# A graph layer whose one-row edges go through a table of events instead of the group solver

## The diff under test

An edge that writes one row r replaces it by a x row r + b x row 255. Such edges leave the solver. Every row write is an event; a histogram finds the 16-edge block of each event; the blocks are gathered; in 68 chunks of 128, events are ranked within their row and put by a one-hot matmul into a table of 64 places a row; scans along the table give two scalars (a, b) at each place. Only edges coupling two rows become solver slots, 126 a group, with their factors scaled by the table; `flush` applies what is left at the end. If there are too many events or coupling edges, more than 64 events in a row, or an edge that couples row 255 with a lower one (`bad`), the solver loops over all edges, 252 a pass. The softmax steps of TensorE, a loop before, are written out.

```diff
-    CAP = P - 1
+    CAP = P - 2
     G = 4
+    RAW = G * CAP // 2
+    RAWS = (NE + RAW - 1) // RAW
+    BK = 16
+    NCH = 68
+    NB4 = 4
+    CB = NCH // NB4
+    KR = P // 2
...
+            def gather_events(b):
+                for c in range(b * CB, (b + 1) * CB):
+                    nc.gpsimd.indirect_dma_start(
+                        out=events[:, c, :], out_offset=None, in_=rec_d.rearrange("(b l) r -> b (l r)", l=BK),
+                        in_offset=bass.IndirectOffsetOnAxis(ap=block_of[:, c:c + 1], axis=0)).then_inc(S[f"ev{b}"], 16)
...
+            gather_blocks()
             pool.wait_ge(S["rec_out"], 48)
+            pool.wait_ge(S["edge_dve"], BLOCKS)
+            gather_events(0)
+            gather_pairs()
+            gather_events(1)
             fields(0)
+            gather_events(2)
             gather_steps(1)
+            gather_events(3)
...
+            def onehot_rows(c):            # ScalarE
+                if c % CB == 0:
+                    act.wait_ge(S["words_ok"], c // CB + 1)
+                if c >= 4:
+                    act.wait_ge(S["T_psum"], c - 3)
+                nc.scalar.activation(onehot[:, c % 4, :], col0[:, :], ACT.Abs, bias=not_t[:, c:c + 1]).then_inc(S["abs_own"], 1)
+                act.wait_ge(S["abs_own"], c + 1)
+                nc.scalar.activation(onehot[:, c % 4, :], onehot[:, c % 4, :], ACT.Relu, bias=1.0, scale=-1.0).then_inc(S["onehot_ok"], 1)
+            def carry_counts(j):
+                act.wait_ge(S["base_next"], j + 1)
+                nc.scalar.activation(base_sum, bank[5][:, 0:D], ACT.Copy).then_inc(S["base_ok"], 1)
+            for c in range(NCH):
+                onehot_rows(c)
+                if c % 2 and c >= 3:
+                    carry_counts((c - 3) // 2)
...
+            def pick_words(b):             # VectorE
+                dve.wait_ge(S[f"ev{b}"], 16 * CB)
...
+            def rank_rows(c):
+                dve.wait_ge(S["cnt_psum"], c + 1)
+                STT(counts_out[:, c % 2, :], bank[2 + c % 2][:, 0:D], 1.0, onehot[:, c % 4, :], ALU.mult, ALU.mult, accum_out=rank[:, c:c + 1]).then_inc(S["rank_own"], 1)
+            def place_events(c):
+                dve.wait_ge(S["rank_own"], c + 1)
+                if c >= 4:
+                    dve.wait_ge(S["T_psum"], c - 3)
+                TS(placed[:, c % 4, 0:KR], col0[:, 0:KR], rank[:, c:c + 1], a_of[:, c:c + 1], ALU.is_equal, ALU.mult)
+                TS(placed[:, c % 4, KR:2 * KR], col0[:, 0:KR], rank[:, c:c + 1], b_of[:, c:c + 1], ALU.is_equal, ALU.mult).then_inc(S["placed_ok"], 1)
...
+                TS(n_groups_i[:, :], bad[0:1, 7:8], float(RAWS), 1.0, ALU.mult, ALU.add).then_inc(S["ngroups"], 1)
...
+            pick_words(0)
+            mix_step(NG12 - 1)
+            pick_words(1)
+            mix_step(NG12)
+            weighted_sum(NG12)
+            for b in range(NB4):
+                tabulate(b)                # rank_rows(c), place_events(c - 1)
+                if b + 2 < NB4:
+                    pick_words(b + 2)
+            place_events(NCH - 1)
+            build_composites()             # scans, look-up of (a, b), the number of passes
+            own_reads(0)
             other_part(0)
-            mix_step(NG12)
             build_L(0)
...
+            def count_rows(c):             # TensorE
+                pe.wait_ge(S["onehot_ok"], c + 1)
+                if c >= 2:
+                    pe.wait_ge(S["rank_own"], c - 1)
+                    if c % 2 == 0:
+                        pe.wait_ge(S["base_ok"], c // 2)
...
+                mm(into, trib[:, :], ones_of[1], start=(c == 0), stop=True).then_inc(S["cnt_psum"], 1)
+            def put_events(c):
+                pe.wait_ge(S["placed_ok"], c + 1)
+                for kb in range(KB):
+                    last = mm(bank[kb][:, 0:TW], onehot[:, c % 4, kb * P:(kb + 1) * P], placed[:, c % 4, 0:TW], start=(c == 0), stop=(c == NCH - 1))
+                last.then_inc(S["T_psum"], 1)
+            for c in range(NCH):
+                count_rows(c)
+                if c >= 2:
+                    put_events(c - 2)
```

More of the change, by code:

```diff
@@ L117, in gnn_layer @@
         stats = prep(NT, 6)
+        ends_f, ends_hi, ends_lo = [prep(PB, parts=EP) for _ in range(3)]
+        slots, counted, upsum = [prep(NCH) for _ in range(3)]
+        block_of = prep(NCH, dt=U32)
+        part_turn, turn = lo_f, hi_f
+        sine, cosine = lo_f, hi_f
+        events = R3[:, 0:NCH * BK * REC].rearrange("p (c w) -> p c w", c=NCH)
+        assert NCH * BK * REC <= 9 * EL + EL * REC
         w1s = R3[:, 0:NX * KB * H].rearrange("p (e k h) -> p e k h", e=NX, k=KB)
         w2s = R3[:, NX * KB * H:].rearrange("p (e k d) -> p e k d", e=NX, k=H // P)
+        early_rows = Carve(R1)
+        ends = early_rows(NB)
+        junk = early_rows(G, NB, dt=BF16)
+        rows = early_rows(G, BL)
         chunk = Carve(R1)
-        ends = chunk(NB)
-        junk = chunk(G, NB, dt=BF16)
-        rows = chunk(G, BL)
+        turned_rows = chunk(KB, G * P)
+        words = chunk(NCH, NW)
+        t_of, not_t, a_of, b_of, rank = [chunk(NCH) for _ in range(5)]
+        is_pair, second, valid, ahead_by, key_of, span = [chunk(NCH) for _ in range(6)]
+        assert chunk.at <= early_rows.at
+        chunk.at = early_rows.at
         recs = chunk(G, REC)
@@ L129, in gnn_layer @@
         pos = chunk(2, G)
-        cur = chunk(5, G)
+        cur = chunk(6, G)
         idx = chunk(2, G, dt=U32)
@@ L135, in gnn_layer @@
         assert chunk.at <= 3 * 4 * D
-        slotmask = chunk(G, P)
+        slotmask = chunk(P)
         hits = chunk(2 * G, P)
         seenat = chunk(2 * G, P, dt=BF16)
+        at_parts = chunk.at
         othpart = chunk(G, P)
@@ L142, in gnn_layer @@
         Wc = chunk(G, P)
+        picked = R1[:, at_parts:at_parts + CB * NW * BK].rearrange("p (c w l) -> p c w l", c=CB, w=NW)
+        assert CB * NW * BK <= 4 * G * P
         Jt = chunk(G, P)
+        at_both = chunk.at
         Both = chunk(G, D)
+        onehot = R1[:, at_both:at_both + 4 * D].rearrange("p (b r) -> p b r", b=4)
         Bmat = chunk(G, D)
@@ L147, in gnn_layer @@
         STm = chunk(G, D)
+        at_gt = chunk.at
         GT = chunk(G, KB * P)
         Vs = chunk(D)
+        scratch = Carve(R1)
+        scratch.at = at_gt
+        counts_out = R1[:, at_gt:at_gt + 2 * D].rearrange("p (b r) -> p b r", b=2)
+        past_it = scratch(CB, BK + 1)
+        mask = scratch(CB, BK)
+        placed = scratch(4, TW + 1)
+        base_sum = scratch(D, dt=BF16)
+        assert scratch.at <= chunk.at
         ident2 = chunk(P)
         col0b = chunk(D, dt=BF16)
+        table = Carve(R1)
+        table.at = at_parts
+        Tab = table(KB, TW)
+        Tc, Tm, Tb = [table(KB, KR) for _ in range(3)]
+        hist3 = table(KB, 3, KR + 1)
+        eqk = table(2, KR)
+        got = table(2, 2, KR)
+        assert table.at <= at_parts + 4 * G * P
         soft = Carve(R4)
@@ L160, in gnn_layer @@
         turned0 = soft(KB, D)
+        swapper = bn[:, 0, 0:P]
+        gam_row = wqT[0:1, 0, 0:P]
+        later = turned0[:, 0, 0:P // 2].bitcast(BF16)
         late = Carve(R4)
@@ L192, in gnn_layer @@
         sought = sb("sought", [P, G])
-        sought_in = sb("sought_in", [P, G])
+        odd = sb("odd", [P, 1])
+        even = sb("even", [P, 1])
+        turned_sign = sb("turned_sign", [P, 1])
+        below = sb("below", [P, 1])
+        prow2 = sb("prow2", [P, 1])
+        rawpos = sb("rawpos", [P, G])
+        always = sb("always", [P, G])
+        slotkey = sb("slotkey", [P, G])
+        sums5 = sb("sums5", [P, 5])
+        c255 = sb("c255", [EP, 1])
+        total2 = sb("total2", [P, 1])
+        gam_pre = sb("gam_pre", [P, 2])
+        padrec = sb("padrec", [P, 2 * REC])
+        bad = sb("bad", [P, 8])
+        neutral = sb("neutral", [P, 12])
+        ab = sb("ab", [P, G, 2])
+        abo = sb("abo", [P, G, 2])
+        mixab = sb("mixab", [P, 4, G])
+        flush = sb("flush", [P, 2, KB])
+        calm = sb("calm", [P, 2, KB])
+        gcol = sb("gcol", [P, 1])
         seen = sb("seen", [P, 2, G])
@@ L570, in gather_blocks @@
+            pool.wait_ge(S["edge_dve"], SPLIT)
+            for c in range(PB):
+                last = TSp(hist_hi[c // half_c][:, c % half_c, :], col0[0:EP, 0:NCH], ends_hi[:, c:c + 1], None, ALU.is_equal)
+            last.then_inc(S["edge_pool"], 1)
+            def gather_blocks():
+                pool.wait_ge(S["blk_seen"], 1)
                 settle(pool)
-                nc.gpsimd.tensor_copy(sought_in[:, :], sought[:, :])
                 TSp(found[:, :], seen[:, 0, :], float(BL), float((NB + 1) * BL), ALU.mult, ALU.add)
@@ L602, in level @@
                     settle(pool)
-                r_mid, r_half, _, r_c, r_s, r_n, r_u, r_e = [recs[:, :, i] for i in range(REC)]
+                first = isinstance(k, int) and k == 0
+                r_lo, r_hi, r_a, _, _, _, r_s, _ = [recs[:, :, i] for i in range(REC)]
```

(178 more changed lines are left out.)

367 lines of the change are left out of this document (243 added, 124 removed).

## What the kernel has to compute

```python
def step(mat, t):
    i, j, theta = t
    c, s = jnp.cos(theta), jnp.sin(theta)
    ri, rj = mat[i], mat[j]                # an index above 255 reads row 255
    mat = mat.at[i].set(c * ri - s * rj)   # an index above 255 writes nothing
    mat = mat.at[j].set(s * ri + c * rj)
    return mat, None
mat, _ = scan(step, eye(256), (src, dst, edge_weight)); m = mat.T
xn = layernorm(x)
x = x + xn @ m + mix(xn)      # mix: softmax over rows, one 256x256 product, a normalisation
x = x + ffn(layernorm(x))     # 8 experts, the best 2 of each row
```

## Baseline

| | |
|---|---|
| median of 3 runs | 1023.15 us (1022.58 to 1024.9) |
| span of the profiled execution | 1025.9 us |
| that execution's own time | one of the three runs, which lie between 1022.58 and 1024.9 us |
| busy PE / DVE / ACT / POOL | 938.6 / 727.5 / 666.8 / 591.1 us |
| chain that ended last | PE 54%, DVE 9%, issue 8%, DMA 5%, POOL 4%, ACT 3% |

### Its profile

How to read it: one execution, slowest core, us unless ns; L and a number is a source line. 1 busy time by engine, 2 the same in 40 slices (tenths; PEclk the granted TensorE clock), 3 DMA queues, 4 the chain that set the end, 5 groups by cost and what they waited for, 6 DMA issues and landing times.

```text
span 1025.9 us, 26100 instructions
## 1 busy us (share of the span) xinstructions
PE 938.6 (91%) x6344; PEld 820.2 (80%) x6345; DVE 727.5 (71%) x2604; ACT 666.8 (65%) x1906; POOL 591.1 (58%) x930
## 2 busy tenths in 40 slices
PE   6799979899999999999998719999999989999997
PEld 4567768788888888888775519989989979999997
DVE  5965579789999889998758844444444457777775
ACT  5587737677777777776538726666656646666664
POOL 7713675566666566666426744666643246666664
PEclk8899989999999999999999959999999999999999
DMA  7432116610011000022215643434432223333332
GB/s 221 114 114 54 26 27 201 196 17 17 17 25 25 17 17 17 20 25 21 18 62 172 203 144 99 149 116 127 122 89 66 65 77 102 103 100 98 108 106 67
DMA packets 64804, 86.19 MB, mean 84 GB/s; under 512 B 18226, under 2 KB 53008, under 8 KB 64506
## 3 DMA queue, kind: packets, MB, share of 16 engines
q1 hardware_dynamic: 44903, 43.17, 15.3%
q0 software_dynamic: 19280, 42.04, 14.9%
q10 hardware_dynamic: 576, 0.54, 0.2%
HBM read 54.18 MB, written 33.02 MB: 85 GB/s over the span
## 4 chain that ended last, share of the span: by engine, by line
PE 54%; DVE 9%; issue 8%; DMA 5%; POOL 4%; ACT 3%; DVEq 1%; SPq 0%; POOLq 0%; ACTq 0%
PE banks L1922 16%; PE banks L1932 15%; PE banks L1746 5%; PE banks L1688 4%; PE banks L1757 4%; PE banks L1698 4%; POOL send_d L671 3%; DMA R<-incl_d,R 3%; PE banks L1913 2%; ACT R L761 2%; PE banks L1874 1%; PE banks L1729 1%; DVE R L1201 1%; DVE R L1174 1%; DVE Mrot L1256 1%
## 5 line engine op out<-in xcount | busy, mean ns | idle before, releaser
L1922 PE MATMUL banks<-R 128*128 128x128 f32 x1696 | 209.5, 277 | 2.3 <-ACT R L997 2.3
L1922 PEld LDWEIGHTS banks<-R 128*128 128x128 f32 x1696 | 200.4, 194 | 3.0 <-ACT R L997 2.9
L1932 PE MATMUL banks<-R 128*128 x848 | 200.4, 379 | 0.0
L1010 ACT ACTIVATE R<-banks,b1c 128x128 f32<-128x128 f32 x424 | 143.3, 364 | 52.0 <-PE banks L1922 50.1
L1932 PEld LDWEIGHTS banks<-R 128*128 128x128 f32 x848 | 153.1, 190 | 16.4
L997 ACT ACTIVATE R<-banks,bet_c,gam_c 128x128 f32<-128x128 f32 x212 | 85.6, 454 | 105.0 <-PE banks L1913 102.9
L1528 DVE COPY R<-R 128x1024 f32 x106 | 74.1, 699 | 76.9 <-PE banks L1922 62.1
L671 POOL DMA_INDIRECT send_d<-R,slot_all x98 | 96.9, 989 | 50.7 <-issue 42.5
L684 POOL DMA_INDIRECT first_d<-R,dest_now x54 | 58.6, 1086 | 96.3 <-DVE R L1533 86.5
L1746 PEld LDWEIGHTS banks<-R 128*128 128x128 f32 x768 | 95.6, 191 | 17.3 <-ACT R L893 15.7
L1746 PE MATMUL banks<-R 128*128 128x126 f32 (+5 forms) x768 | 104.3, 279 | 4.7 <-ACT R L893 4.7
(11 more groups left out here) (323 smaller groups left out, 1923.7 us busy)
## 6 DMA issues: line engine op xcount, KB each, us to landing
R<-send_d SPq DMA_DIRECT2D x106, 131.0 KB
R<-in_L_ffn_W_dram SPq DMA_DIRECT2D x16, 512.0 KB
R<-in_x_dram SPq DMA_DIRECT2D x14, 512.0 KB, 4.4
R<-in_x_dram SPq DMA_DIRECT2D x5, 1024.0 KB, 10.9
rec_d<-R SPq DMA_DIRECT2D x1, 2800.0 KB
send_d<-zrow SPq DMA_DIRECT2D x14, 131.0 KB, 2.9
send_d<-R,slot_all POOLq DMA_INDIRECT x98
R<-incl_d,R POOLq DMA_INDIRECT x80
```

The source lines that it names most:

```text
L1010: last = nc.scalar.activation(hT[b][:, c, :], bank[2 + 2 * b + c // 2][:, (c % 2) * P:(c % 2 + 1) * P], ACT.Gelu, bias=b1c[:, bass.ds(e, 1 ...
L1922: last = mm(bank[2 + 2 * b + c // 2][:, (c % 2) * P:(c % 2 + 1) * P], w1c[b][:, kb, c * P:(c + 1) * P], xmT[b][:, kb * P:(kb + 1) * P], st ...
L1932: last = mm(bank[6 + b][:, 0:D], hT[b][:, c, :], w2s[:, bass.ds(e, 1), c, :].rearrange("p a h -> p (a h)"), start=(c == 0), stop=(c == H / ...
```

## Forecast, written ahead of the run

The solver loop was taken to set the end between softmax stage and router. 1023 - 335 + 35 + 116 + 16 + 20 = 875, less about 10 given back: 865 us, range 820 to 910.

## Timing with the edit

Run time went down by 7.0%.

| | before | after |
|---|---|---|
| median | 1023.38 us (1022.58 to 1024.9, 4 runs) | 952.39 us (948.44 to 955.78, 4 runs) |
| ratio, 95% interval | | 0.9302 [0.9274, 0.933] |
| span of the profiled execution | 1025.9 us | 952.1 us (its own time 954.0) |
| busy PE / DVE / ACT / POOL | 938.6 / 727.5 / 666.8 / 591.1 us | 723.7 / 560.0 / 476.1 / 465.1 us |

71 us went, not the 158 that were forecast. The slices of the page of after (23.8 us each) show where: TensorE, nearly full there before, has a hole in the fourth and fifth slice, another at the seventh and eighth, and a half-empty stretch from the ninth up to the seventeenth.

What follows compares the result with a forecast made beforehand.

Steps and rivals of the forecast that it cites:

- The solver loop: Between softmax stage and router: 16 passes of 22.3 us, 357 us; one pass stays, so 335 us fall away.
- The way to slower: One edge coupling row 255 with a lower row sends all edges through 397 further passes, about 9.7 ms; slower 0.05.
- The softmax stage: Last two softmax steps stand on VectorE behind two batches of gathered events; end about 185 instead of 150 us, +35.
- the delay ahead of the table: Records leave at 125 us, each batch is 17 gathers of 0.98 us, second lands near 168 us: +35 us.
- about 10 given back: A softmax stage with less ScalarE search, and overlap, save about 10 us of the summed 875.
- The table: 68 chunks at 1.7 us, every second waiting around ScalarE, TensorE and back: 116 us; two word pickings between batches: 16.
- Composites and round trips: Added work counted after chunks and pickings: composites, two round trips and the count, about 20 us.

## Afterwards

### Why the forecast had the direction and missed the size

**The solver loop: right.** The forecast took 15 of 16 passes away at 22.3 us, 335 us. From first to last transform the loop went from 352.5 to 24.1 us: 328. The pass that stays is longer than one in a row of passes: its first transform took 3.78 us, the next 2.05. As forecast, the coupling edges fitted one pass; the 252 edges that the forecast gives to one group are what a pass of four groups holds. The 150.95 us that it gives as the start of the loop's matmuls is not their start, which is the first transform at 146.4; its sum does not use it. The way to slower, all edges going through the loop, was not taken.

**The softmax stage: wrong, and the cause of the miss.** The step that failed is the delay ahead of the table: by the forecast the second batch of gathered events lands near 168 us and the softmax stage ends about 185 instead of 150, +35, less about 10 given back. It ended at 249.3 us against 146.2 before: +103 where +25 was counted. The 64 us between 185 and 249 have three parts:

- The records left for DRAM at 135.9 us, not at the estimated 125: 11 us. TensorE idled 21 us ahead of the histogram, while GpSimd made 50 one-hot columns in 34.9 us that the forecast had not priced; seven of the 50 took 16.9 us of that, each about as long as the VectorE work beside it. With those columns on VectorE alone, in two instructions of 1.9 us, the kernel took 943.7 us instead of 952.4. The gain is 8.7 and not 21, mostly since TensorE then waited 7.5 us for a scan on VectorE.
- From there to 202.7 us, when TensorE was let go, it took 67 us where 43 were counted (125 to 168): 24 us. The records took 12.9 us to land (at 148.8), the gathers and fields the other 54. In the forecast 34 gathers of 0.98 us make 33 of the 43, and for the other 10 it names nothing. A gather was priced by its busy time; from one to the next it is 1.25 us, as the timeline of GpSimd shows, and the row that the price came from had its 0.34 us of idle beside each. So 34 gathers take 42.5 us, and the coupling edges' own four gathers and the fields, which were not counted, come to most of the other 11.

```profile
150.82 0.94 POOL L703 DMA_INDIRECT R<-rec_d,R  x1 [0.31 <-issue]
152.07 0.94 POOL L703 DMA_INDIRECT R<-rec_d,R  x1 [0.30 <-issue]
```

- From 202.7 us to the end of the softmax stage 47 us passed where 17 were counted: 30 us. The forecast had two steps standing behind VectorE's pickings; three stood, as TensorE's first spread of the coupling edges is queued ahead of step 10 and waits for fields that GpSimd makes behind 34 gathers (idle 50.5 us). Then the three steps, the hits and two pickings ran one after another, and behind its waits TensorE ran slower: three groups of matmuls took some 6 us more together than the same groups in the steps before.

That about half of these 64 us was order, and not work, is shown: with the three softmax steps put ahead of the spread, the hits and the pickings, and nothing else changed, the kernel took 918.8 us, 33.6 less; with only the coupling edges' gathers put first, 931.3. With the softmax steps first and the columns on VectorE together it took 910.9: 41.5 us less, nearly the sum of both gains (42.3). The Trainium skill, GPSIMD Engine Reference, section "Key points", puts VectorE at about twice GpSimd's speed in elementwise work; here the columns took 34.9 us on GpSimd and 3.8 on VectorE, a larger ratio, but with 50 small instructions against two large ones, and with the seven slow ones among the 50.

**The table: right.** 116 us of chunks and 16 of picking were forecast, 136 measured, and the reason given, a wait around ScalarE, TensorE and back at every second chunk, is shown: with the carried sums left out, the pace for two chunks fell from 3.49 to 2.34 us and the stage from 136 to 99. Composites and round trips took 15 us where 20 stood.

Summed up: 78 us too little for the softmax stage, 7 too many off the loop, 4 too few for the table, 5 too many for the composites: 84 of the 87 us between 865 and 952.

**What stays.** The change is faster by 71 us because 328 us of solver passes gave way to a table stage of 136 us, 15 us of composites and round trips, and 103 us of waiting and added work in the softmax stage. Of these 103, 41.5 are shown to be removable, by the order and the columns together. The rest was not tested; it is read from the trace of the kernel that has the softmax steps first and the columns on VectorE. There the records landed at 140.5 us, the gathers ended at 193.7, and one picking and the hits ended at 208.5, where the table began. Against the 146.2 us at which the softmax stage ended before, that is some 47 us of gathers and 15 of VectorE's new work, in series. Starting the table one batch of gathers sooner brought only 3.7 us more: VectorE's pickings then stand between the chunks. A table with a faster carry together with the better order was not tried.

### What to carry to other kernels

When a change adds work that feeds a later stage, go through each engine's queue in order and ask what stands behind the first instruction that needs the new data: one early wait on TensorE (50.5 us here) holds three steps that need nothing of it. Price a string of like instructions by the distance from one start to the next, not by the busy time of one, and price every string in the diff, on the slow engines first, with an eye on what runs beside it (a GpSimd comparison took 0.46 us here, and up to 4.58 beside VectorE work). A round from ScalarE to TensorE and back, once in two chunks, sets a pace that no engine's busy share shows.

### What the runs showed of the hardware that was not expected

A GpSimd comparison of 125x68 to bf16 took 0.46 us in the median of 50, over half of the 0.85 us of a scalar instruction on 125x800 in f32. But seven of the 50 took 1.6 to 4.6 us, 16.9 us together, and they ran beside long VectorE instructions and lasted about as long: one comparison of 3.83 us beside one of 3.49, one of 4.58 beside two of 3.48 and 0.98. (First the comparisons: count, shortest, median and longest in ns, first and last start; then VectorE's timeline.)

```profile
L663 POOL TENSOR_SCALAR R<-col,R x50: 441/456/4580, 77.4 to 111.9; 125x68 bf16<-125x68 f32 x50
L663 POOL TENSOR_SCALAR R<-col,R x1: 3828/3828/3828, 77.4 to 77.4; 125x68 bf16<-125x68 f32 x1
L663 POOL TENSOR_SCALAR R<-col,R x2: 454/2517/4580, 88.4 to 88.8; 125x68 bf16<-125x68 f32 x2
...
77.42 3.49 DVE L1292 TENSOR_TENSOR R<-R,col 125x3200 bf16<-125x3200 f32 x1
88.79 3.48 DVE L1292 TENSOR_TENSOR R<-R,col 125x3200 bf16<-125x3200 f32 x1
92.19 0.98 DVE L1297 SCALAR_TENSOR_TENSOR R<-R 125x800 f32<-125x800 f32 x1
```

The pattern is the same in the other runs that keep the columns on GpSimd; that the two engines hold each other up there is not tested by itself. The VectorE instruction of 3.49 us took as long in the run without columns on GpSimd. On VectorE 25 of those columns in one 125x1700 comparison took 1.92 us.

TensorE's granted clock fell to 0.50, its lower level of 1.2 GHz, in the stretch from 175 to 200 us in which it had nothing to do, and the first matmuls behind the wait ran slowly: the scores of softmax step 10 took 5.24 us against 3.45 for the same eight matmuls of the steps before, in these lines of the chain of waits of after.

```profile
127.19 3.45 PE banks L1922 x8
...
205.06 5.24 PE banks L1922 x8
```

The sums of steps 11 and 12 behind the next two waits took 6.56 and 5.12 us against 3.62 for step 9, with a granted clock of 0.55 and 0.72 in their stretches.

```profile
230.06 6.56 PE L1943 MATMUL banks<-R 128*128 128x256 f32 x16 [11.14 <-DVE R L1223]
...
243.21 5.12 PE L1943 MATMUL banks<-R 128*128 128x256 f32 x16 [5.71 <-DVE R L1223]
```
